# 32-row logits tiles, a quarter of feed-down moved, and the spread states shared by VectorE and ScalarE

## The edit

The logits become tiles of 32 rows by 64 columns. Queries use four tile positions and keys the other four, for which neighbouring quarters of the key weights are swapped in the input arrays. Key logits lie in the banks of the scores, query logits in two banks of their own, one of which the projection shares; hidden and feed-down banks move too. The last quarter of feed-down runs in the next step, behind the values. The hidden layer's low parts come after all its high parts. Of the spread states, ScalarE makes one half in two instructions and VectorE the other half in one. The order of VectorE's work changes: the spread before the normalisation, the sum after feed-down behind the mask, and the high relus before the division. The core of the diff:

```diff
-        bank_of = {"kt": X[:, 0, :], "h0": X[:, 1, 0:T], "h1": X[:, 1, T:2 * T], "wo": X[:, 1, :],
-                   "x0": X[:, 2, :], "z1": X[:, 2, :], "z2": X[:, 2, :], "eT": X[:, 2, :], "e": G[2],
-                   "qk": G[2], "l0": G[0], "l1": G[1], "ff": G[2], "ff_last": G[0],
+        bank_of = {"kt": X[:, 0, :], "kl0": X[:, 0, 0:T], "kl1": X[:, 1, 0:T], "wo": X[:, 1, 0:T], "e": G[2][:, T:2 * T],
+                   "h0": G[2][:, 0:T], "h1": G[2][:, T:2 * T], "h0_last": X[:, 1, 0:T], "h1_last": X[:, 1, T:2 * T],
+                   "x0": X[:, 2, :], "z1": X[:, 2, :], "z2": X[:, 2, :], "eT": X[:, 2, :],
+                   "qk": G[0], "ql0": G[0][:, 0:T], "ql1": G[1][:, 0:T], "ff": G[2], "ff_last": G[0],
                    "wo_last": X[:, 0, :], "v": G[3], "h2": G[3][:, 0:T], "h3": G[3][:, T:2 * T],
                    "bias_rest": G[2], "warm": G[0]}
+
+        def hidden_bank(b, k):
+            return bank_of[f"h{k}_last" if k < 2 and b >= U - 2 else f"h{k}"]
...
                     pe.wait_ge(s["heads_lo_ready"], f // NB + 1)
-                if f < NB:
-                    ck.wait("x0_dim", f, 2, 1)
-                else:
-                    ck.wait("xdim_stored", f - NB, 2, 1)
-                ck.wait("t2_ready", f - 3, 1, 1)
+                ck.wait("q_features", f - 1, 2, 1)
                 if f == 2:
                     pe.wait_ge(s["e_bias_ready"], 2)
                     pe.wait_ge(s["e_masked_ready"], 8)
+                to = [bank_of["qk"][:, j * T:(j + 1) * T] for j in range(2)]
+                hi, lo = ([whole[:, f // NB % 2, j * P:(j + 1) * P] for j in range(2)] for whole in (heads_hi, heads_lo))
                 for j in range(2):
-                    to, cols = bank_of["qk"][:, j * T:(j + 1) * T], slice(j * P, (j + 1) * P)
-                    hi, lo = heads_hi[:, f // NB % 2, cols], heads_lo[:, f // NB % 2, cols]
-                    mm(to, hi, x_hi[:, f % NB, :], start=True, stop=False)
-                    mm(to, lo, x_hi[:, f % NB, :], start=False, stop=False)
-                    if j == 0:
-                        ck.wait("x_lo_ready", f, 1, 1)
-                    last = mm(to, hi, x_lo[:, f % NB, :], start=False, stop=True)
+                    mm(to[j], hi[j], x_hi[:, f % NB, :], start=(j == 0), stop=False, skip_group_check=True)
+                    mm(to[j], lo[j], x_hi[:, f % NB, :], start=False, stop=False, skip_group_check=True)
+                ck.wait("x_lo_ready", f, 1, 1)
+                for j in range(2):
+                    last = mm(to[j], hi[j], x_lo[:, f % NB, :], start=False, stop=True, skip_group_check=True)
                 last.then_inc(s["projected"], 1)
 
-            def logits(f, j):
-
-                to = [bank_of["l0"], bank_of["l1"]]
-                if j == 1:
-                    if f > 0:
-                        logits_read(f - 1, 0)
-                        logits_read(f - 1, 1)
-                    ck.wait("copies_ready", f, 1, 1)
-                    pe.wait_ge(s["coef_ready"], 2 * (f // NB + 1))
-                half = [slice(0, HALF), slice(HALF, P)]
-                for g in range(NG):
-                    mm(to[g][:, j * T:(j + 1) * T], coef[half[g], f // NB, j, :], lin[half[g], j, :], start=True, stop=False,
-                       tile_position=(HALF * g, 0), skip_group_check=True)
-                if j == 1:
-                    ck.wait("squares_ready", f, 1, 1)
-                for g in range(NG):
-                    last = mm(to[g][:, j * T:(j + 1) * T], cst[half[g], C_NEG:C_NEG + P], sq[half[g], j, :], start=False, stop=True,
-                              tile_position=(HALF * g, 0), skip_group_check=True)
-                if j == 0:
-                    last.then_inc(s["logits_ready"], 1)
+            def logits(f):
+
+                if f > 0:
+                    ck.wait("pw_ready", f - 1, 2, 2)
+                else:
+                    pe.wait_ge(s["coef_ready"], 2)
+                ck.wait("squares_ready", f, 1, 1)
+
+                def each_tile(what, weights_of, start):
+
+                    for j in range(2):
+                        for to in range(SUB):
+                            row = to ^ j
+                            rows = slice(HC * row, HC * (row + 1))
+                            out_rows, in_cols = (slice(HALF * (i % 2), HALF * (i % 2 + 1)) for i in (to, row))
+                            last = mm(bank_of[f"{'qk'[j]}l{to // 2}"][out_rows, :], weights_of(j)[rows, in_cols], what[rows, j, :],
+                                      start=start, stop=not start, tile_position=(HC * row, HALF * (to % 2)), skip_group_check=True)
+                    return last
+
+                each_tile(lin, lambda j: coef[:, f // NB, j, :], True)
+                each_tile(sq, lambda j: cst[:, C_NEG:C_NEG + P], False).then_inc(s["logits_ready"], 1)
 
...
             def attend_states(a):
 
-                ck.wait("state_ready", a, 1, 1)
-                ck.wait("q_features", a, 2, 2)
+                ck.wait("state_ready", a, 2, 2)
+                ck.wait("rest_of_states_ready", a, 1, 1)
...
+                if b < U - 2:
+                    ck.wait("t2_ready", b - 1, 1, 1)
+                    for e in range(NB):
+                        if b == quant_step(Q_PRODUCT, e):
+                            ck.wait("e_rescaled", e, 1, 1)
+                else:
+                    ck.wait("pw_ready", U - 1, 2, 2)
+                    ck.wait("t1_ready", b, 1, 1)
                 hi, lo = up_hi[:, b // NB % 2, :], up_lo[:, b // NB % 2, :]
                 for k in range(FB):
-                    if k == 0:
-                        ck.wait("pw_ready", min(b + 1, U - 1), 2, 2)
-                        ck.wait("t1_ready", b, 1, 1)
+                    if k == 0 and b == U - 1:
+                        ck.wait("relu_ready", b - 1, 2, 2)
                     if k == 2:
                         ck.wait("v_biased", min(b + 2, U - 1), 1, 1)
-                    if k % 2 == 0 and b == U - 1:
-                        ck.wait(("relu_ready", "high_relu_ready")[k // 2], b - 1, 2, 2)
-                    to, cols = bank_of[f"h{k}"], slice(k * P, (k + 1) * P)
+                        if b == U - 1:
+                            ck.wait("high_relu_ready", b - 1, 2, 2)
+                    to, cols = hidden_bank(b, k), slice(k * P, (k + 1) * P)
                     mm(to, hi[:, cols], h1_hi[:, :], start=(k % 2 == 0), stop=False, skip_group_check=True)
                     mm(to, lo[:, cols], h1_hi[:, :], start=False, stop=False, skip_group_check=True)
-                    if k % 2 == 0:
-                        continue
-                    if k == 1:
-                        ck.wait("h1_lo_ready", b, 1, 1)
-                    for j in (k - 1, k):
-                        mm(bank_of[f"h{j}"], hi[:, j * P:(j + 1) * P], h1_lo[:, :], start=False, stop=True, skip_group_check=True)\
-                            .then_inc(s["hidden_ready"], 1)
+                ck.wait("h1_lo_ready", b, 1, 1)
+                for k in range(FB):
+                    mm(hidden_bank(b, k), hi[:, k * P:(k + 1) * P], h1_lo[:, :], start=False, stop=True, skip_group_check=True)\
+                        .then_inc(s["hidden_ready"], 1)
...
                 if g.f is not None:
                     values_in(g.f)
+                if g.c is not None:
+                    feed_down(g.c, range(3, FB))
+                if g.f is not None:
                     project(g.f)
                 if g.i == 0:
                     scores(g.a, 1)
@@ -603,28 +591,27 @@
                 if g.f is not None:
                     if g.f == 0:
                         exp_biases(range(0, 1), B, "bias_summed")
-                    logits(g.f, 1)
-                    logits(g.f, 0)
+                    logits(g.f)
+                if g.quant(Q_TURN) is not None:
+                    transpose_quantised(g.quant(Q_TURN))
+                if g.b is not None:
+                    hidden(g.b)
                 if g.a is not None:
                     attend(g.a)
-                if g.quant(Q_TURN) is not None:
-                    transpose_quantised(g.quant(Q_TURN))
-                if g.quant(Q_PRODUCT) is not None:
-                    multiply_quantised(g.quant(Q_PRODUCT))
-                if g.b is not None:
-                    hidden(g.b)
+                if g.f is not None:
+                    transpose_keys(g.f)
                 if g.more:
                     transpose_z("z2", g.c, z2, "z2_ready", "z2_transposed")
                 if g.pre is not None:
                     transpose_z("x0", g.pre, z0[:, g.pre, :], "z0_ready", "z0_transposed")
                     if g.pre == 0:
                         keep_warm(1)
-                if g.f is not None:
-                    transpose_keys(g.f)
+                if g.quant(Q_PRODUCT) is not None:
+                    multiply_quantised(g.quant(Q_PRODUCT))
+                if g.b is not None:
+                    feed_down(g.b, range(0, 3))
```

(102 more changed lines are left out.)

4 lines of the change are left out of this document (removed).

## The computation

```python
def _favor_phi(x, omega):
    x = x * D_HEAD ** (-0.25)
    u = jnp.einsum('bhsd,dm->bhsm', x, omega)
    nrm = 0.5 * jnp.sum(x * x, axis=-1, keepdims=True)
    phi = jnp.concatenate([jnp.exp(u - nrm), jnp.exp(-u - nrm)], axis=-1)
    return phi * M_FEAT ** (-0.5)
...
# each layer: causal linear attention in chunks of 128 tokens
kv_pre = jnp.cumsum(kv, axis=2) - kv
ks_pre = jnp.cumsum(ksum, axis=2) - ksum
scores = jnp.einsum('bhcim,bhcjm->bhcij', Qc, Kc)
scores = jnp.where(mask, scores, 0.0)
num = jnp.einsum('bhcij,bhcjd->bhcid', scores, Vc) + jnp.einsum('bhcim,bhcmd->bhcid', Qc, kv_pre)
den = scores.sum(-1) + jnp.einsum('bhcim,bhcm->bhci', Qc, ks_pre)
out = num / (den[..., None] + ATT_EPS)
...
h1 = _layer_norm(out + a, g1[l], be1[l])
y = jax.nn.relu(jnp.einsum('bsd,df->bsf', h1, W1[l]) + bf1[l])
y = jnp.einsum('bsf,fd->bsd', y, W2[l]) + bf2[l]
out = _layer_norm(h1 + y, g2[l], be2[l])
...
# beside it, on the normalised input
acc = jax.lax.dot_general(x_q, weight_q, ...)
x = x + attention_stack(xn) + quantised(xn)
```

## The kernel as it stood

| what | value |
|---|---|
| median of 3 runs | 318.4 us (317.78 to 318.97) |
| the profiled execution | 317.33 us, span of its slowest core 315.5 us |
| TensorE matmul busy | 287.5 us (91%), 7,006 instructions |
| VectorE busy | 270.1 us (86%), 818 instructions |
| ScalarE busy | 205.5 us (65%), 503 instructions |
| GpSimd busy | 216.8 us (69%), 360 instructions |
| TensorE clock granted on the 8 cores | 0.984 to 0.991 of full |

### One profiled run, no edit

One profiled execution on the slowest core, in us unless ns is written; L12 is line 12 of the kernel. 1 busy time (PEld: TensorE's weight loads), 2 busy tenths in 40 slices (PEclk: granted clock), 3 DMA queues, 4 the chain that ended last, 5 costly groups with the idle time before them and its releaser, 6 DMA issues.

```text
span 315.5 us, 16769 instructions; the slowest of 8 cores (313.2 to 315.5 us)
## 1 busy us (share of the span) xinstructions
PE 287.5 (91%) x7006; PEld 253.7 (80%) x7006; DVE 270.1 (86%) x818; ACT 205.5 (65%) x503; POOL 216.8 (69%) x360
## 2 busy tenths in 40 slices
PE   7699999999999999999999999999999999999691
PEld 5478978888888889888888888888888789888491
DVE  3679699989989989999988998998898898896976
ACT  3556857777667678667578677588577487586130
POOL 6558476877767867867768868778767777765142
PEclk9997999999999999999999999999999999999978
DMA  4612211012211011210111310110120100000001
GB/s 115 190 33 38 27 35 39 11 29 25 40 36 31 18 29 22 44 34 20 32 30 18 45 34 19 35 29 17 37 44 19 32 5 3 4 5 2 19 3 51
DMA packets 11899, 10.26 MB, mean 33 GB/s; under 512 B 1328, under 2 KB 11568, under 8 KB 11824
## 3 DMA queue, kind: packets, MB, share of 16 engines
q1 hardware_dynamic: 11824, 9.19, 14.2%
HBM read 8.66 MB, written 0.52 MB: 29 GB/s over the span
## 4 chain that ended last, share of the span: by engine, by line
PE 55%; DVE 29%; issue 10%; DMA 2%; POOL 2%; SPq 1%; DVEq 0%; ACT 0%; POOLq 0%
PE G L560 12%; DVE st L838 8%; PE G L395 6%; DVE z L804 5%; PE G L400 5%; PE B L473 4%; PE B L485 4%; PE X L499 4%; PE B L461 4%; DVE pw L813 2%; PE X L427 2%; DMA xin<-in_x 2%; PE X L536 2%; POOL rstd L1146 2%; PE X L543 1%
## 5 line engine op out<-in xcount | busy, mean ns | idle before, releaser
L713 ACT ACTIVATE qm<-G,e_masked 128x256 f32<-128x256 f32 x192 | 72.8, 504 | 0.0
L1144 POOL TENSOR_TENSOR vep<-mv,powers 128x2 f32<-128x2 f32 x52 | 10.2, 196 | 57.8 <-DVE mv L799 57.6
L560 PE MATMUL G<-w,relu 128*128 128x128 f32 x384 | 48.2, 279 | 0.3 <-DVE relu L998 0.3
L1184 POOL COPY vbd<-vtok 32x256 f32<-32x256 f32 x96 | 43.7, 455 | 5.3 <-DVE vtok L888 0.8
L560 PEld LDWEIGHTS G<-w,relu 128*128 128x128 f32 x384 | 45.8, 195 | 0.6 <-DVE relu L998 0.5
L1195 POOL TENSOR_TENSOR hs<-z,r 128x256 f32<-128x256 f32 x24 | 35.6, 1484 | 14.1 <-DVE z L804 14.1
L804 DVE TENSOR_SCALAR z<-t,mv,rstd 128x128 f32<-128x128 f32 x88 | 33.5, 421 | 11.1 <-POOL rstd L1146 10.9
L701 ACT ACTIVATE feat<-G,e_bias 128x256 f32<-128x256 f32 x48 | 20.1, 470 | 31.2 <-PE G L400 29.0
L1146 POOL TENSOR_TENSOR rstd<-vep,powers 128x2 f32<-128x2 f32 x52 | 36.6, 705 | 4.1
L665 ACT ACTIVATE lin<-G 128x512 f32<-128x512 f32 x24 | 14.3, 597 | 35.3 <-PE G L381 35.3
L395 PE MATMUL G<-lin,coef 64*128 64x256 f32 x192 | 31.9, 399 | 4.5 <-issue 4.1
(11 more groups left out here) (116 smaller groups left out, 775.3 us busy)
## 6 DMA issues: line engine op xcount, KB each, us to landing
r<-in_rows SPq DMA_DIRECT2D x20, 112.0 KB, 3.8
w<-in_weights SPq DMA_DIRECT2D x15, 115.0 KB, 2.3
w<-in_weights SPq DMA_DIRECT2D x10, 115.5 KB, 2.2
w<-in_weights SPq DMA_DIRECT2D x10, 96.0 KB, 2.0
w<-in_weights SPq DMA_DIRECT2D x1, 576.0 KB, 10.1
xin<-in_x SPq DMA_DIRECT2D x4, 128.0 KB, 6.9
result<-x_tok SPq DMA_DIRECT2D x4, 128.0 KB, 1.8
r<-in_rows SPq DMA_DIRECT2D x1, 384.0 KB, 9.1
```

Source lines behind the costliest of these rows:

```text
L560: last = mm(to[:, n * P:(n + 1) * P], relu[:, k, n * P:(n + 1) * P], weights(b, W_2 + k * P), start=(k == 0 and n == 0), stop=(k == FB - 1 ...
L713: act.activation(qm[:, g, e, :], bank_of[("l0", "l1")[g]][:, 0:T], ACT.Exp, bias=e_masked[:, e, f // NB, g:g + 1]).then_inc(s["q_masked"], 1)
L1184: g_.tensor_copy(vbd[part, f % 2, :, :, c * D1:c * D1 + D].rearrange("p n h k -> p (n h) k"), vtok[part, :, :].rearrange("p n (h k) -> p ( ...
```

## Measured

Change in run time: -2.9%.

| kernel | median | ratio to the kernel before (95% interval) |
|---|---|---|
| before | 318.09 us (316.75 to 318.97, 4 runs) | 1 |
| after | 308.57 us (306.89 to 310.68, 4 runs) | 0.971 (0.964 to 0.978) |

The change makes the kernel 9.5 us or 2.9% faster. The profiled execution has a span of 307.1 us on its slowest core; granted clocks of the 8 cores lie between 0.967 and 0.993.

The account below looks back on a forecast made before the run. TensorE's order of work was taken to set the period: 11.7 - 0.9 (logits) + 0.2 (new waits) = 11.0 us a step. Over 23 steps, 318.4 - 23 x 0.7 = 302 us, range 296 to 312.

Parts of the forecast that it names:

- the new waits: Between projection and logits, for shared banks, masked scores, squares and last query features: 0.2 us of new TensorE idle time a step.
- TensorE sets the step: In the repeated stretch of about 11.7 us, TensorE, busy 11.36 us, sets the period and the other engines wait for it.
- Logits from 2.0 to 1.1 us with eight tiles side by side: In TensorE's logits: two rounds, 0.70 + 0.43 = 1.1 us, replace four of 2.0 us, so 0.9 us a step leaves.
- VectorE's half of the spread: In the spread states: VectorE loses half of their 1.25 us, 0.6 us a step, and ScalarE gains about as much.
- VectorE down to 9.7 us a step: VectorE's busy time in a step: 10.30 - 0.6 = 9.7 us, with its own waits just under the period.
- ScalarE has room: ScalarE's busy time in a step: 8.23 + 0.6 = 8.8 us, so it can take its part of the spread states.
- Start and end as before: Outside the 23 steps: start and end of the kernel keep their time, so only 23 x 0.7 us is subtracted.
- The slower outcome through ScalarE's loop (323 us): Rival: new waits close a loop through ScalarE, logits, projection and hidden layer, 11.9 us a step, 323 us; slower given 0.09.

## Looking back

### Why the prediction was right in its direction and too high in its gain

The forecast was 302 us, 5% faster, with 296 to 312 as its range; the kernel took 308.57 us, 2.9% faster. The direction and the cause of the gain were right, and the time lies in the range. One term of the sum (the new waits) was much too small, one (the shared spread) was missing, and the two misses partly cancelled, which is luck: the spread's 6.6 us, for which nothing was counted, made up for most of the 7.5 us by which the new order cost more than the 4.6 us allowed.

**The main cause of the measured outcome.** The kernel gains because TensorE, which set the step, needs 1.1 us for the logits in place of 2.0, and because the spread of the states over the features is shared by VectorE and ScalarE. It gains only 9.5 us because the new order of work and banks gives back more than half. In steps from one kernel to the next: sharing the spread in the old order brought 318.1 to 311.5 us (6.6 us gained); the new order and banks, with the old tiles and the shared spread, 311.5 to 323.6 us (12.1 us lost); the new tiles 323.6 to 308.6 us (15.0 us gained). With banks and order alone changed, and neither new tiles nor a shared spread, the kernel took 335.7 us against 317.9 before (ratio 1.054, interval 1.049 to 1.059), so the order's cost is 17 to 18 us where VectorE spreads all the states. Putting back only the whole spread on VectorE into the changed kernel gave 321.7 us and putting back only the old tiles 323.6 us, so each of the two gains is needed even to break even.

**TensorE sets the step: right for the kernel before.** It was busy in 11.36 of 11.70 us, and when only its wait for the states was taken away, by sharing the spread in the old order, the kernel went to 311.5 us (ratio 0.980). In the changed kernel it no longer sets the step alone: the chain of waits also runs through VectorE, GpSimd and ScalarE.

**Logits from 2.0 to 1.1 us with eight tiles side by side: right.** In the chain they last from 159.18 to 160.30. The Trainium skill, page "TensorEngine Tiling (Array Packing)", section "Available Configurations", lists eight independent tiles for 32 rows by 64 columns; the trace agrees, as sixteen tile products now take 1.1 us where eight with twice the columns and rows took 2.0. The 0.9 us a step were counted whole, as 20.7 us; in the new order the tiles were worth 15.0 us.

**The new waits, allowed for with 0.2 us a step: the step that failed.** With the old tiles and a shared spread in both orders, the mean step is 11.70 us in the old order and 12.17 us in the new one, so 0.5 us a step. The waits that the forecast named are small: TensorE waits 0.3 us a step for ScalarE's squares (6.3 us in 21 times), and 0.4 us in the whole kernel for the query features whose bank the projection shares. The forecast did not follow `x_lo`, GpSimd's low part of the projection's input. GpSimd makes it behind the inverse deviation of the attention norm (`rstd`), which in turn waits for the output projection, now the last thing that TensorE does in a step. In the order before, the output projection came ahead of feed-down: from its start to the low part of the next projection were 4.8 us, now 4.2 with the wait in it (medians over the timelines). The path from the end of the output projection over the norm to `x_lo` takes 3.5 us (153.95 to 157.41), just longer than TensorE's other work in between, and closes a loop of 11.4 us. The low part of the projection starts 0.44 us behind the high part, and 0.12 us where `x_lo` is left out or made earlier, so TensorE stands 0.3 us a step; with the whole spread on VectorE it stands 0.9 us (0.98 behind). Making `x_lo` ahead of the inverse deviation, with nothing else changed, gave 305.0 us (ratio 0.959, interval 0.954 to 0.963). So 3.6 of the 6.6 us missed lie in the place of `x_lo`, and 1.4 at the end of the kernel; the other 1.6 stay open. What else makes up the order's 12 us was not taken apart.

**VectorE's half of the spread, counted only as room for VectorE: mis-sized.** It got no term in the sum. It is worth 6 us in the old order and 12 us in the new one (ratio 1.008 against 0.971), for two different reasons. In the old order TensorE waited for the states (5.1 us in 20 times), and this wait went. In the new order the reason is GpSimd: `x_lo` takes 730 ns when no spread runs beside it, 1118 ns beside half of it (706 ns) and 1640 ns beside all of it (1237 ns); the last 0.52 us make 12.0 us over 23 steps. The Trainium skill, page "SBUF — State Buffer", section "SBUF: two separate sides", says that VectorE and GpSimd share a pair of ports, that a VectorE instruction with two inputs in SBUF holds it as an exclusive lock against a GpSimd instruction that reads SBUF, and that the loser blocks. The traces agree in kind and not in size: the delays are 0.39 and 0.91 us, each about 0.3 us less than the spread's instruction, where blocking for the whole of it would be 0.71 and 1.24 us. The measured delays are what counts here.

**VectorE down to 9.7 us a step: too low.** It was busy in 10.63 of 11.53 us. Over the whole kernel its busy time fell from 270.1 to 262.5 us, not by the 14 us of the forecast: the spread went from 29.9 to 16.9 us, but the normalisations that now run behind or beside `x_lo` went from 33.5 to 39.6 us (421 to 489 ns each), and to 407 ns where `x_lo` was made earlier. In the step shown it is not on the chain of waits; elsewhere the chain touches it a few times, so part of the 1.6 us left open may lie there.

**ScalarE has room: right.** It took 9.96 us of an 11.53 us step, 1.1 of which the step forecast from does not hold, so 8.8 as forecast. Its part of the spread was 0.9 us and not 0.6. Its copy in front of the squares and its key features still waited for TensorE.

**Start and end as before: slightly wrong.** The end is 1.4 us longer (22.7 to 24.1 us), and so in every kernel with the new order (24.0 to 24.8 us), while sharing the spread in the old order left it at 22.6. On the slowest core the granted clock was 0.50 over 6 us where it was 0.66 over 5, and among the cores of the changed kernel the end goes from 22.0 us at a mean clock of 0.96 to 25.3 us at 0.78. So much of it goes with the clock; no run changed the clock alone, and the share is not shown.

**The slower outcome through ScalarE's loop (323 us): did not come.** A longer loop did close, but through VectorE, GpSimd and then ScalarE's squares, and the gains outweighed it. The loop that was feared is near, though: with `x_lo` made earlier, the chain of the slowest core runs from the logits through ScalarE's relu and masked features (`qm`) to the next `x_lo` and round again in 11.6 us.

### What to carry to other kernels

When work is reordered on a busy engine, follow every operand of the moved instructions back through all engines to the work that now comes later, not only the operands and banks that the change names: here 0.7 us of GpSimd work, for which TensorE never waited in the kernel before, cost 3.6 us, more than a quarter of the 13.1 us that the change gives with it in a better place. An instruction that feeds the busy engine belongs ahead of the work in its queue that can wait, and not beside a long VectorE instruction like the spread, which reads two inputs from SBUF. And undo each part alone, in the new kernel and in the old one: the shared spread was worth 6 us in the old order and 12 in the new one, and the cost of the order itself (12 to 18 us) showed only when the parts were undone.

### What the runs showed of the hardware

- A GpSimd subtraction of 128x256 f32 lasted 730 ns with no spread beside it, 1118 ns beside a VectorE multiplication of 706 ns and 1640 ns beside one of 1237 ns. The delay is some 0.3 us less than the VectorE instruction, in both sizes; the two start within 0.03 us of each other. The product `hs`, of the same size as the subtraction, took 735 ns with no spread beside it, and 995 and 1539 ns in the order before, where it starts 0.16 us behind a multiplication of 709 or 1240 ns. In all four cases the GpSimd instruction ends 0.45 us behind the VectorE instruction (medians of the slowest core).
- It goes both ways: VectorE's normalisation (128x128) had a mean of 489 ns where it follows on the heels of `x_lo` and 407 ns where `x_lo` was made earlier.
- Sixteen matmuls of 32 rows by 64 columns at eight positions (the f32 product over 256 columns, linear part and squares) took 1.1 us together, against 2.0 us for eight matmuls in two tiles of 64 rows by 128 columns. The records show four rounds of eight tiles (the f32 product makes two records of each matmul); the eight of a round start within 0.1 us, and the next round follows after 0.22 us. In the kernel before a round of two tiles took the same 0.22 us. The changed kernel gives them four banks, so two groups of 32 rows write one bank side by side, each to its own half of the partitions.
